# Dense experts in a two-block network kernel: the norm's scale multiplied into the first weights, one split input per half, and every down block in three split products

### What does this kernel compute?

```python
def _L1_ffn_ref(hidden_states, rn_g, rn_b, router_w, router_b, ln_g, ln_b, w1, b1, w2, b2):
    normed = _layernorm(hidden_states, rn_g, rn_b)
    logits = einsum('bld,ed->ble', normed, router_w) + router_b
    top_w, top_idx = top_k(logits, 2)
    top_w = softmax(top_w)
    combine = einsum('blke,blk->ble', one_hot(top_idx, 8), top_w)
    out = 0
    for e in range(8):
        h = _layernorm(hidden_states, ln_g[e], ln_b[e])
        h = gelu(einsum('bld,di->bli', h, w1[e]) + b1[e])      # w1[e]: 128 x 512
        h = einsum('bli,id->bld', h, w2[e]) + b2[e]            # w2[e]: 512 x 128
        out = out + combine[..., e:e + 1] * h
    return out

x = x + cross_attention_0(norm(x), ctx)
x = x + gated_recurrence_0(norm(x))
x = x + top_k_experts_0(norm(x))
x = x + cross_attention_1(norm(x), ctx, mask)
x = x + state_space_1(x)
x = x + _L1_ffn_ref(x, ...)
```

### What does the change do?

The scale of each expert's norm is multiplied into w1 by GpSimd, ahead of the split of w1. The norm's shift goes through w1 as 32 products of one column (one for each expert and block of 128 inner rows), made before the scaling, and is added to b1 by two small additions; gelu takes the sum as its bias. So all eight experts of a half use one input, split once. The 32 products stand where filler products kept TensorE busy. The second half of the down block is split too: its rounded part is made by ScalarE, its remainder by VectorE, and GpSimd splits all of w2 and not half. The low part of w2 takes the place of w2 in memory, but for the last expert. Lengths and priorities of the scheduler's table are replaced, so that the order of the tasks differs in many places.

```diff
-        self.w2 = sb("w2", [P, E1 * I1 // P, D])
-        self.w2_lo = sb("w2_lo", [P, E1, 2, D], F32R)
+        self.w2, self.w2_lo = one_home(nc, ctx, ("c_w2", [P, E1 * I1 // P, D], F32), ("c_w2_lo", [P, E1 * I1 // P, D], F32R))
...
-        self.w2_hi = sb("w2_hi", [P, E1, 2, D], F32R)
+        self.w2_hi = sb("w2_hi", [P, E1 * I1 // P, D], F32R)
...
+def shifts(chip, bank, columns, base):
+
+    for k in columns:
+        e, m = k // MOE_M, k % MOE_M
+        last = chip.nc.tensor.matmul(bank[:, k - base:k - base + 1], chip.w1[:, e, m * P:(m + 1) * P],
+                                     chip.weight("ln_bT")[:, e:e + 1], start=True, stop=True, skip_group_check=True)
+    return last
...
-        keep_warm(5, bank_f)
+        keep_warm(2, bank_f)
+        pe.wait_ge(chip.ffn1_in, 32)
+        shifts(chip, bank_f, range(0, 3), 0)
         pe.wait_ge(aff_ready, HALVES)
         for g in range(2):
             half = slice(S * g, S * g + S)
             last = nc.tensor.matmul(bank_w[TE * g:TE * g + TE, 0:S], chip.aff[half, 0:TE], chip.ident[half, half], start=True, stop=True)
         last.then_inc(affT_ps, 1)
-        keep_warm(9, bank_f)
+        shifts(chip, bank_f, range(3, 12), 0)
         pe.wait_ge(key_ready, 1)
         for g in range(2):
             rows = slice(TE * g, TE * g + TE)
             last = nc.tensor.matmul(bank_w[S * g:S * g + S, P:P + TE], key[rows, :], chip.ident[rows, rows], start=True, stop=True)
         last.then_inc(keyT_ps, 1)
-        keep_warm(4, bank_f)
+        shifts(chip, bank_f, range(12, 16), 0).then_inc(shift_ps, 1)
...
+        dve.wait_ge(shift_ps, 1)
+        nc.vector.tensor_tensor(chip.shift[:, 0:16], bank_f[:, 0:16], chip.weight("b1")[:, 0:16], ALU.add)
...
-        add("w1_part", 0, "POOL", 1.9, ("w1_part", 0, e - 1) if e else ("d_norm", 1), e=e)
+        add("w1_part", 0, "POOL", 2.5, ("w1_part", 0, e - 1) if e else ("d_norm", 1), e=e)
     for e in range(E1):
-        add("w2_part", 0, "POOL", 1.0, ("w2_part", 0, e - 1) if e else ("w1_part", 0, E1 - 1), e=e)
+        add("w2_part", 0, "POOL", 1.9, ("w2_part", 0, e - 1) if e else ("w1_part", 0, E1 - 1), e=e)
...
-    prob, h_parts = one_home(nc, ctx, ("d_prob", [P, 4, UP, KV], F32), ("d_h_parts", [P, 2, 2, 2, HALF], F32R))
-    h_hi, h_lo = h_parts[:, :, 0, :, :], h_parts[:, :, 1, :, :]
+    prob, h_hi = one_home(nc, ctx, ("d_prob", [P, 4, UP, KV], F32), ("d_h_hi", [P, 2, M, HALF], F32R))
...
-    fT_e = sb("fT_e", [P, 2, HALF])
-    fT_hi = sb("fT_hi", [P, 2, HALF], F32R)
-    fT_lo = sb("fT_lo", [P, 2, HALF], F32R)
+    fT_hi = sb("fT_hi", [P, HALVES, HALF], F32R)
+    fT_lo = sb("fT_lo", [P, HALVES, HALF], F32R)
...
+    w2_last = sb("w2_last", [P, M, D], F32R)
+    w2_lo = lambda e: w2_last[:] if e == E1 - 1 else chip.w2_lo[:, e * M:(e + 1) * M, :]
...
-        for _ in range(3):
-            dense(bank_o)
+        dense(bank_o)
+        pe.wait_ge(chip.ffn1_in, 32)
+        shifts(chip, bank_e[3], range(16, 18), 16)
         for task in ORDER:
             what, k, *rest = task
             u, c = k, rest[0] if rest else 0
             if what == "d_x":
-                fill(task, bank_e[2])
+                if u == 0:
+                    shifts(chip, bank_e[3], range(18, 28), 16)
                 pe.wait_ge(xn_ready["d_"][u].sem, xn_ready["d_"][u].at(1))
                 transposed(bank_d[u], chip.xn, u, dx_ps[u])
             elif what == "q":
                 if u == 0:
-                    fill(task, bank_e[2])
+                    shifts(chip, bank_e[3], range(28, 32), 16).then_inc(shift_ps.sem, 1)
...
+                if k == 1:
+                    pe.wait_ge(shifted.sem, shifted.at(1))
...
-                    pe.wait_ge(x_split.sem, x_split.at(i + 1))
+                    pe.wait_ge(x_split.sem, x_split.at(u + 1))
                 if i:
                     pe.wait_ge(h_ready.sem, h_ready.at((i - 1) * M + 2 * part + 2))
                 for m in (2 * part, 2 * part + 1):
                     inner = slice(m * P, (m + 1) * P)
                     bank = pair(bank_h[part])[:, m % 2, :]
-                    nc.tensor.matmul(bank, chip.w1_hi[:, e, inner], fT_hi[:, i % 2, :], start=True, stop=False)
-                    nc.tensor.matmul(bank, chip.w1_hi[:, e, inner], fT_lo[:, i % 2, :], start=False, stop=False)
-                    last = nc.tensor.matmul(bank, chip.w1_lo[:, e, inner], fT_hi[:, i % 2, :], start=False, stop=True)
+                    nc.tensor.matmul(bank, chip.w1_hi[:, e, inner], fT_hi[:, u, :], start=True, stop=False)
+                    nc.tensor.matmul(bank, chip.w1_hi[:, e, inner], fT_lo[:, u, :], start=False, stop=False)
+                    last = nc.tensor.matmul(bank, chip.w1_lo[:, e, inner], fT_hi[:, u, :], start=False, stop=True)
...
-                if part == 0:
-                    pe.wait_ge(h_split.sem, h_split.at(i + 1))
-                    for m in (0, 1):
-                        nc.tensor.matmul(bank_y[i % 2][:, 0:HALF], chip.w2_hi[:, e, m, :], h_hi[:, i % 2, m, :],
-                                         start=(m == 0), stop=False, skip_group_check=True)
-                        nc.tensor.matmul(bank_y[i % 2][:, 0:HALF], chip.w2_hi[:, e, m, :], h_lo[:, i % 2, m, :],
-                                         start=False, stop=False, skip_group_check=True)
-                        last = nc.tensor.matmul(bank_y[i % 2][:, 0:HALF], chip.w2_lo[:, e, m, :], h_hi[:, i % 2, m, :],
-                                                start=False, stop=False, skip_group_check=True)
-                else:
-                    pe.wait_ge(h_ready.sem, h_ready.at(i * M + M))
-                    for m in (2, 3):
-                        last = nc.tensor.matmul(bank_y[i % 2][:, 0:HALF], chip.w2[:, e * M + m, :], h[:, i % 2, m, :],
-                                                start=False, stop=(m == M - 1), skip_group_check=True)
+                pe.wait_ge(h_split.sem, h_split.at(2 * i + part + 1))
+                for m in (2 * part, 2 * part + 1):
+                    nc.tensor.matmul(bank_y[i % 2][:, 0:HALF], chip.w2_hi[:, e * M + m, :], h_hi[:, i % 2, m, :],
+                                     start=(m == 0), stop=False, skip_group_check=True)
+                    nc.tensor.matmul(bank_y[i % 2][:, 0:HALF], chip.w2_hi[:, e * M + m, :], h_lo[:, i % 2, m, :],
+                                     start=False, stop=False, skip_group_check=True)
+                    last = nc.tensor.matmul(bank_y[i % 2][:, 0:HALF], w2_lo(e)[:, m, :], h_hi[:, i % 2, m, :],
+                                            start=False, stop=(m == M - 1), skip_group_check=True)
                 last.then_inc((y_ps if part else h_half_used).sem, 1)
...
-            elif what == "x_e":
-
-                e, i = rest[0], u * E1 + rest[0]
-                act.wait_ge(fx_sb[u].sem, fx_sb[u].at(1))
-                if i >= 2:
-                    act.wait_ge(x_split.sem, x_split.at(i - 1))
-                nc.scalar.activation(fT_e[:, i % 2, :], fT[:, u, :], ACT.Identity, scale=chip.weight("ln_gT")[:, e:e + 1],
-                                     bias=chip.weight("ln_bT")[:, e:e + 1]).then_inc(x_scaled.sem, 1)
...
+            elif what == "high_b":
+                i = u * E1 + rest[0]
+                act.wait_ge(h_ready.sem, h_ready.at((i + 1) * M))
+                nc.scalar.activation(h_hi[:, i % 2, 2:4, :], h[:, i % 2, 2:4, :], ACT.Identity).then_inc(h_high_b.sem, 1)
...
-                                         bias=chip.weight("b1")[:, e * M + m:e * M + m + 1]).then_inc(h_ready.sem, 1)
+                                         bias=chip.shift[:, e * M + m:e * M + m + 1]).then_inc(h_ready.sem, 1)
...
+                gain = chip.weight("ln_gT")[:, e:e + 1]
+                if e == 0:
+                    pool.wait_ge(shift_ps.sem, shift_ps.at(1))
+                steps.done(nc.gpsimd.tensor_scalar(chip.w1[:, e, :], chip.w1[:, e, :], gain, None, ALU.mult))
                 steps.done(nc.gpsimd.tensor_copy(chip.w1_hi[:, e, :], chip.w1[:, e, :]))
                 nc.gpsimd.tensor_tensor(chip.w1_lo[:, e, :], chip.w1[:, e, :], chip.w1_hi[:, e, :].bitcast(F32),
                                         ALU.subtract).then_inc(w1_split.sem, 1)
             elif what == "w2_part":
                 e = rest[0]
-                rows = slice(e * M, e * M + 2)
-                steps.done(nc.gpsimd.tensor_copy(chip.w2_hi[:, e, :, :], chip.w2[:, rows, :]))
-                nc.gpsimd.tensor_tensor(chip.w2_lo[:, e, :, :], chip.w2[:, rows, :], chip.w2_hi[:, e, :, :].bitcast(F32),
+                rows = slice(e * M, (e + 1) * M)
+                steps.done(nc.gpsimd.tensor_copy(chip.w2_hi[:, rows, :], chip.w2[:, rows, :]))
+                nc.gpsimd.tensor_tensor(w2_lo(e), chip.w2[:, rows, :], chip.w2_hi[:, rows, :].bitcast(F32),
                                         ALU.subtract).then_inc(w2_split.sem, 1)
-            elif what == "high":
+            elif what == "high_a":
                 i = u * E1 + rest[0]
```

(67 more changed lines are left out.)

### What did one profiled run look like?

The page is one execution under the profiler, slowest core; times in us unless marked ns, Lnnn a source line. Parts: engine busy times, 40 slices in busy tenths (PEclk is TensorE's granted clock), DMA queues, the critical chain, the costliest instruction groups (busy, mean ns, idle before and its releaser), DMA issues.

```text
span 212.9 us, 4066 instructions; the slowest of 8 cores (210.3 to 212.9 us)
## 1 busy us (share of the span) xinstructions
PE 191.9 (90%) x1438; PEld 137.3 (65%) x1438; DVE 146.9 (69%) x415; ACT 120.9 (57%) x316; POOL 52.5 (25%) x102
## 2 busy tenths in 40 slices
PE   6698789988899999998999998987699999999993
PEld 6443444444344599995334456674499999999993
DVE  1339878888874655645477667768988998786743
ACT  2242495967933333334297769832776776767540
POOL 7202200000010100001799993006131422122200
PEclk9889999999999999999999999999999999999999
DMA  6999999980000000000000000000003200070000
GB/s 66 284 320 335 332 334 325 351 263 0 3 0 2 0 3 0 0 3 0 2 3 2 3 0 3 5 0 0 0 0 106 96 2 5 2 217 8 0 0 25
DMA packets 3529, 16.49 MB, mean 77 GB/s; under 512 B 404, under 2 KB 1718, under 8 KB 2742
## 3 DMA queue, kind: packets, MB, share of 16 engines
q1 hardware_dynamic: 3094, 15.98, 24.1%
q10 hardware_dynamic: 416, 0.26, 0.6%
HBM read 15.96 MB, written 0.28 MB: 76 GB/s over the span
## 4 chain that ended last, share of the span: by engine, by line
PE 66%; DVE 15%; ACT 10%; issue 3%; DMA 3%; POOL 1%; SPq 0%; DVEq 0%; ACTq 0%
PE d_bk L1548 6%; PE d_bk L1524 4%; PE d_bk L1396 4%; PE d_bk L1526 4%; PE d_bk L1525 4%; PE b_x L657 4%; PE b_w L535 3%; PE b_c L670 3%; PE d_bk L1386 3%; PE b_y L670 3%; DMA c_ctx_t<-ctxT 3%; PE d_bk L1464 3%; DVE b_xc L935 2%; PE d_bk L1541 2%; PE d_bk L1539 2%
## 5 line engine op out<-in xcount | busy, mean ns | idle before, releaser
L1656 ACT ACTIVATE d_h<-d_bk,c_w 128x256 f32<-128x256 f32 x64 | 26.7, 470 | 14.4 <-PE d_bk L1526 13.7
L535 PE MATMUL b_w<-b_warm 128*128 128x512 bf16 x117 | 29.8, 379 | 0.0
L1524 PE MATMUL d_bk<-d_fT_hi,c_w_hi 128*128 128x256 f32 x64 | 21.3, 333 | 0.0
L1691 POOL CAST d_h_parts<-d_h 128x512 fp32r<-128x512 f32 x15 | 9.6, 640 | 39.3 <-ACT d_h L1656 39.3
L1588 ACT ACTIVATE d_prob<-d_bk,d_negtop 128x128 f32<-128x128 f32 x64 | 17.9, 387 | 2.2 <-PE d_bk L1396 1.8
L535 PEld LDWEIGHTS b_w<-b_warm 128*128 128x128 bf16 x117 | 11.4, 98 | 10.4 <-issue 0.3
L1525 PE MATMUL d_bk<-d_fT_lo,c_w_hi 128*128 128x256 f32 x64 | 17.9, 280 | 0.0
L1526 PE MATMUL d_bk<-d_fT_hi,c_w_lo 128*128 128x256 f32 x64 | 17.9, 279 | 0.0
L855 POOL TENSOR_TENSOR c_rstd<-c_ve,c_neghalf 128x2 f32<-128x2 f32 x6 | 4.2, 699 | 54.3 <-DVE c_ve L875 54.3
L1744 DVE TENSOR_REDUCE d_negtop<-d_bk 128x4 f32<-128x512 f32 x16 | 10.7, 687 | 7.6 <-PE d_bk L1386 7.6
L1548 PE MATMUL d_bk<-d_h,c_w 128*128 128x256 f32 x60 | 15.6, 382 | 0.0
(11 more groups left out here) (296 smaller groups left out, 474.1 us busy)
## 6 DMA issues: line engine op xcount, KB each, us to landing
c_w<-ffn_w SPq DMA_DIRECT2D x2, 2048.0 KB, 20.1
c_gate<-ffn_gate SPq DMA_DIRECT2D x1, 2048.0 KB, 28.6
c_up<-ffn_up SPq DMA_DIRECT2D x1, 2048.0 KB, 34.2
c_down<-ffn_down SPq DMA_DIRECT2D x1, 2048.0 KB, 39.5
c_kd<-token_weights SPq DMA_DIRECT2D x2, 768.0 KB, 5.5
c_w<-pack SPq DMA_DIRECT2D x1, 1224.0 KB, 11.4
c_w<-pack SPq DMA_DIRECT2D x1, 594.0 KB, 10.6
c_ctx_t<-ctxT SPq DMA_DIRECT2D x2, 256.0 KB, 7.3
```

The costliest lines, as they stand in the source:

```text
L535: nc.tensor.matmul(bank_f, warm[:, 0:P], warm[:], start=True, stop=True)
L1524: nc.tensor.matmul(bank, chip.w1_hi[:, e, inner], fT_hi[:, i % 2, :], start=True, stop=False)
L1656: nc.scalar.activation(h[:, i % 2, m, :], pair(bank_h[m // 2])[:, m % 2, :], ACT.Gelu, bias=chip.weight("b1")[:, e * M + m:e * M + m + 1]) ...
```

### How long did it take before?

| | us |
|---|---|
| time, median of 3 (lowest to highest) | 215.42 (214.02 to 228.31) |
| time of the profiled execution | 214.62 |
| its span on the slowest core | 212.9 |
| spans of the eight cores | 210.3 to 212.9 |
| TensorE busy | 191.9 (90%) |
| VectorE busy | 146.9 (69%) |
| ScalarE busy | 120.9 (57%) |
| GpSimd busy | 52.5 (25%) |

### What did the forecast say?

TensorE in the dense experts was taken to set the end: 0.3 us added for products, 2.1 saved in experts, 0.3 at the first expert, so -2.1 from about 214.8 gives 212.7 us, range 210.6 to 216.2.

### What happened to the run time?

The kernel now needs 9.0% more time.

The changed kernel takes 233.65 us (median of 4, 232.58 to 233.96) against 214.72 us; the ratio is 1.0897, with a 95% interval of 1.0816 to 1.0978. It is about 19 us slower. The traced execution took 232.58 us, with a span of 230.8 us on core 0 against 212.9.

What follows compares the result with a forecast made beforehand.

Steps and rivals of the forecast that it cites:

- The clock's price: TensorE behind one-column products at 68 and 99 us: clock falls behind both would cost 2 to 3 us each; outside the sum.
- the strongest to the other side: One-column products leave TensorE's array nearly empty, its clock falls; with worse attention order 219.5 us; one fall "quite possible".
- about 12 us more work for GpSimd: GpSimd's weight pieces: about 12 us more, estimated from its casts and smaller splits; it was mostly idle from 127.6 to 143.8.
- the 155 us by which the forecast had the weights ready: GpSimd's split weights for the dense experts: ready before 155 us despite the added work.
- 2 us "with slack": GpSimd's queue: a small norm step may wait up to 2 us behind a weight piece, with slack.
- 0.14 us for each of 15 experts: TensorE, dense experts' down half: six split products (0.71 us) replace four plain passes (0.86 us); 2.1 us saved in all.
- the slack that was claimed for them: ScalarE and VectorE in the experts swap alike: 16 scalings against 15 copies, 14 input splits against 15 remainders.
- the longer way to the second half of the down block: Experts: the second remainder comes after the second gelu and a copy; the down blocks can trail an expert.
- 0.3 us for a first expert that starts sooner: First expert loses ScalarE's 0.60 us scaling while TensorE has other work; counted as 0.3 us saved.
- 0.3 us of queue for the products: TensorE: four one-column products ahead of the query product add 0.3 us; the others mostly replace equal filler.

### Why was the prediction wrong?

**The outcome.** The forecast was 212.7 us, a gain of 2.1; measured were 233.65 us against 214.72. The main cause is the clock of TensorE. The 32 products of one column took the place of filler of 512 columns, the granted clock fell to 0.50 (1.2 GHz, where 1.00 is 2.4) at 68 us and again at 105 us, and the second time it stayed there for some 30 us (24 to 34 over the eight cores), through most of the attention's score products. Added alone to the kernel before, these products cost 13.4 us (227.7 against 214.3). Taken alone out of the changed kernel they give back 9.7 us (224.0 against 233.7); the gain is smaller there because another delay, below, shows up once the clock is up.

**The clock's price was the step that failed.** The forecast named this way as the strongest to the other side and called one fall quite possible, but its sum had no term for it, and beside the sum it priced each of two falls at 2 to 3 us. For the fall in the front stage that price was near. From the router's transpose to the transposes at the end of the front stage it took 28.3 us on every core before and 32.5 us on core 0 after (29.7 to 32.6 over the cores): the clock was back at 78 us, and the fall cost 1.4 to 4.3 us. For the second fall the price was off by a factor of four. Behind it comes attention, and there the clock stayed at 0.50 from 105 to 135 us on core 0 while TensorE counted as busy for 9.67 of 10.00 us, and a score product took 1.06 us against 0.61. From the end of the front stage to the last score product the kernel lost 12.6 us on this core, 10.9 of them among the score products (31.8 us against 20.9).

The clearest proof is one execution of the kernel before with the products added. Two cores reached the first score product within 0.1 us of each other. On one the clock came back at 107 us, the second fall cost 3.1 us up to the last score product, and the span was 214.7 us; on the other it came back at 135 us, the second fall cost 14.2 us, and the span was 225.9. So a few microseconds is right for a fall that ends soon (here after 7 us), and what the forecast had wrong is how long the fall lasts. A fall has to be priced by all the work that runs until it ends. What ends one isn't shown: the same attention began at a low clock on both cores.

The page "TensorE: Matmul & The Clock Gate" of the Trainium skill, section "Part 1: The HAM clock gate", says that the array runs at 1.2 GHz unless recent activity holds it at 2.4. The traces agree on the two levels. They show besides that a full busy time in the profile did not keep the clock up: it fell to 0.50 while TensorE counted as busy for 3.67 and 4.00 of 4.00 us with products of one column.

**GpSimd's load was under-sized, and its slack was no slack.** The forecast had about 12 us more work for GpSimd, estimated from its casts and smaller splits; its busy time rose by 20.5 us (52.5 to 73.0). A cast of 128x512 takes 0.61 us, but the scaling of a w1 piece took 1.57, so a w1 piece is 3.57 us and not 1.90. GpSimd's pieces ended at 156.3 us against 127.6, behind the 155 us by which the forecast had the weights ready; that alone cost nothing, since the first expert began at 175.3 us. With the clock down this cost nothing: leaving the scaling out left the median span of the cores at 229.7 us (229.3 with it), and GpSimd then even stood idle for 17.6 us ahead of the norm step that the state space block begins with: the attention had become slow enough for it to catch up. With the clock up, the one-column products left out, it costs 7.2 us (224.0 us with the scaling, 216.8 without): that norm step of 0.72 us stands behind the pieces in the queue and VectorE waits 7.7 us for it. The forecast said 2 us "with slack".

**A step was missing: GpSimd and VectorE in each other's way.** The forecast asked when GpSimd is ready, not what runs beside it. The last four pieces in which GpSimd splits w2 now lie beside the first half's norm, row scaling and convolution on VectorE. These took 1.82, 1.58 and 5.05 us in the changed kernel and 0.60, 0.59 and 2.91 before, 4.4 us in all. TensorE had nothing to do meanwhile (0.00 us busy from 156 to 158 us), and the clock was at 0.50 again from 160 to 162 us. The stretch from the last score to the first expert grew by 5.3 us. With products, scaling and these four pieces all out, the three steps took 0.60, 0.59 and 2.92 us, the stretch was 29.5 us as before, and the time fell from 216.8 (products and scaling out) to 212.2 us. Only the four pieces differ between these two runs. It is their place in the new order of the tasks that makes them collide, and not GpSimd's longer work: with the scaling left out GpSimd stood idle for 17.6 us, more than the 7.6 us that the four need, and they still ran behind the norm step and beside the convolution (5.06 us). The kernel before had all pieces ahead of that norm step. That moving them back would win most of these 4.6 us is likely by this and not shown, as no run did it.

The page "SBUF — State Buffer" of the Trainium skill, section "Who interferes with whom", says that GpSimd shares a pair of memory ports with VectorE, and that a VectorE instruction with two inputs in SBUF, or a tensor_scalar in a two-port mode, waits for a whole GpSimd instruction that reads SBUF and was issued first. The traces agree: one convolution step (two inputs in SBUF) took 0.48 us alone and up to 1.51 us beside GpSimd's pieces, whose subtraction takes 1.27 us, and a copy out of PSUM took 0.69 us with or without them.

**The experts were right.** The forecast saved 0.14 us for each of 15 experts by six split products in place of four plain passes, 2.1 us in all. Measured: the period went from 3.00 to 2.84 us, and the time from the first expert to the end from 57.9 to 55.5 us, 2.4 us less, with 55.5 to 56.1 us in all runs that kept the new down block. ScalarE and VectorE had the slack that was claimed for them, and the longer way to the second half of the down block cost nothing: TensorE was busy for all of 180 to 220 us. With products, scaling and four pieces out, the time is 212.2 us, a ratio of 0.9902 (0.9872 to 0.9932); that kernel leaves out parts of the answer, so this is what the new experts are worth and not a time that the change can be had for. The forecast's 0.3 us for a first expert that starts sooner doesn't show there: the stretch up to it is 29.5 us as before. The 0.3 us of queue for the products could not be seen beside the clock.

### What carries over to other kernels?

The busy time of a profile doesn't say whether work can stand in for filler: here one-column products with the same busy time as the filler let the clock fall. Before such products replace it, look at what follows, and price a lost clock at half speed for all the work until it is back, with a range that holds the long case too (here 3.1 us and 14.2 us for the same fall). When work is moved to an engine off the critical path, ask three things of its queue: how long one piece is, which small step of the critical path stands behind it, and which instructions of its neighbour take longer beside it. Look too at where a scheduler puts the pieces: idle time ahead of them is worth nothing if they stand behind the step that ends it. Test two suspected costs together and apart: here one of them was worth 0 us or 7.2 us, depending on the other.

### What did the runs show of the hardware that was not expected?

- The clock fell to 0.50 with products of one column in fp32, on every core, with TensorE busy by the profile for 3.67 and 4.00 of 4.00 us; with fp32 products of 128 columns at the same pace (0.11 us a pass) it was 1.00 from 78 to 99 us. With a filler of 512 columns ahead of every second product (but for the first three) it still fell in the front stretch on all eight cores and held behind the back stretch on seven.
- Entered at a low clock, the attention ran for some 30 us before the clock was back (scores at 1.06 us) on most cores, while entered at full clock it kept it (0.61 us, clock 1.00). On one core of eight the clock came back after 1.2 us of the same attention, and stayed.
- A multiplication of 128x512 fp32 by a value per partition took 1.57 us on GpSimd, where a cast of the same size to fp32r took 0.61 and a subtraction of two such blocks 1.27.
